# First four steps of the layer stage placed inside the expert stage, and weight remainders made by GpSimd

### What is the reference?

```python
h = layernorm(x) * (1 + ca) + sa;  x = x + ga * L0_attn(h)     # retention
h = layernorm(x) * (1 + cb) + sb;  x = x + gb * L0_ffn(h)      # attention, then 8 dense experts of width 512
# modulation rows of L1
h = layernorm(x) * (1 + ca) + sa;  x = x + ga * L1_attn(h)     # two transformer layers
h = layernorm(x) * (1 + cb) + sb;  x = x + gb * L1_ffn(h)      # attention, then a mixture of 8 experts

# one transformer layer of L1_attn
xl = ln(x, ln1_g, ln1_b);  q, k, v = xl @ wq + bq, xl @ wk + bk, xl @ wv + bv   # q, k rotated
x = x + attention(q, k, v) @ wo
hid = ln(x, ln2_g, ln2_b) @ w1 + b1
x = x + (hid * sigmoid(1.702 * hid)) @ w2
```

### What does the change do?

Steps -2, -1, 0 and 1 of stage C are run on DVE and POOL inside steps 17 and 18 of stage B (`B` is 16), in the slots listed in `C_STEPS`; DVE and POOL enter stage C at step 2, PE and ACT at step 1. SyncE loads the rows of samples 0 to 3 at the end of steps 16 and 18 of stage B. The norm of X waits for its own pair alone, the write of Z also for the first products of the last pair, whose weights lie in that memory. `before_c` waits until the last pair's gated result is made (`y`), not until it is added to X. The remainders of the first feed-forward weights, `w1_lo_c`, are made by POOL in steps 3 and 4, not by DVE in step 3. PE and ACT are changed as DVE and POOL are, except that their `rest` begins at step 1.

```diff
@@ -80,9 +80,9 @@
             behind(i)
 
 
-def pipeline_of_two_layers(lag, step, lead, next_from, next_step):
-
-    for i in range(-lead, 2 * B + lag):
+def pipeline_of_two_layers(lag, step, first, next_from, next_step):
+
+    for i in range(first, 2 * B + lag):
         step(Step(i, layers=2))
         if i >= next_from[0]:
             next_step(i - next_from[0] + next_from[1])
@@ -684,6 +684,7 @@
         SCALE_B = float(D) ** -0.5
         LAG_B = 4
         W2_BEHIND, GATED_BEHIND = 3, 4
+        C_STEPS = {(B + 1, 6): -2, (B + 1, 12): -1, (B + 2, 4): 0, (B + 2, 10): 1}
         h_banks = [banks[k] for k in (3, 4, 5)]
         s_bank = [banks[4] if a == 1 else banks[1] for a in range(B)]
         v_bank = [banks[5] if a == 1 else banks[2] for a in range(B)]
...
@@ -950,10 +951,14 @@
                                         in1=w2_hi[:, j * DF0:(j + 1) * DF0].bitcast(fp32), op=ALU.subtract)\
                     .then_inc(split_done, 1)
 
-        def dve_b(dve):
+        def dve_b(dve, c_step):
             def step(i):
                 norms, atts, outs, turned = (samples(i, lag) for lag in range(4))
                 for k in range(SLOTS_S):
+                    if (i, k) in C_STEPS:
+                        dve.wait_ge(in_c, 48)
+                        dve.wait_ge(prep_c, 4)
+                        c_step(Step(C_STEPS[i, k], layers=2))
                     for a in atts if k == 4 else ():
                         dve.wait_ge(SB["s_mm"], SB.n("s_mm", a + 1))
                         dve.wait_ge(SB["ex"], SB.n("ex", (a - 1) * NT))
...
@@ -1061,10 +1066,14 @@
                     step(i)
             return early, rest
 
-        def pool_b(pool):
+        def pool_b(pool, c_step):
             def step(i):
                 norms = samples(i, 0)
                 for k in range(SLOTS_S):
+                    if (i, k) in C_STEPS:
+                        pool.wait_ge(in_c, 48)
+                        pool.wait_ge(prep_c, 4)
+                        c_step(Step(C_STEPS[i, k], layers=2))
                     m, c = chunk_at(i, k, GATED_BEHIND)
                     if m is not None and c % CH == CH - 1:
                         e = c // CH
...
@@ -1122,13 +1131,23 @@
                         load_gates(m, e)
             for i in range(B + LAG_B):
                 step(i)
-
+                if i == B:
+                    mod_rows_c(sp, 0)
+                    mod_rows_c(sp, 1)
+                if i == B + 2:
+                    mod_rows_c(sp, 2)
+                    mod_rows_c(sp, 3)
+
+        def mod_rows_c(sp, b):
+            sp.wait_ge(SCZ["z"], SCZ.n("z", b - 1))
+            load_rows(sp, mod_row, modb, 1, 0, 2, b, b % 2)
 
         def modulate_dve(dve, S, L, s):
 
             if s.live(-1):
                 norm_apply(dve, L, 2, s.b(-1), s.p(-1), X, used=(S, "za"))
             if s.live(-2):
+                dve.wait_ge(SBP["x"], SBP.n("x", s.b(-2) // 2 + 1))
                 norm_stats(dve, L, 2, s.b(-2), s.p(-2), X)
 
         def modulate_pool(pool, S, L, s, rows):
@@ -1138,6 +1157,7 @@
                 pool.wait_ge(L["xn"], L.n("xn", b * NT + NT))
                 pool.wait_ge(S["z"], S.n("z", b - 1))
                 pool.wait_ge(mod_row[p], (s.half(-1) + rows) * 16 + 16)
+                pool.wait_ge(SBP["h"], SBP.n("h", (PAIRS - 1) * CHUNKS + CH * (b // 2 + 1)))
                 nc.gpsimd.tensor_tensor(out=zm[:, p, :, :], in0=xn[2][:, p, :, :],
                                         in1=modb[:, p, D:2 * D].unsqueeze(1).to_broadcast([128, NT, D]),
                                         op=ALU.mult).then_inc(S["za"], 1)
...
@@ -1269,9 +1292,12 @@
                     pe.wait_ge(L2["h"], L2.n("h", s.b(1) - 3))
                     pe.wait_ge(L["h"], L.n("h", s.b(1)))
                     norm_transpose(pe, L, 0, s.b(1), s.p(1), banks[0])
-            pipeline_of_two_layers(LAG_C, step, 2, D_FROM, d_step)
+            return step, rest
...
+            def rest():
+                pipeline_of_two_layers(LAG_C, step, 1, D_FROM, d_step)
+
             def step(s):
                 if s.i == 2:
                     for l in range(2):
...
@@ -1436,7 +1460,15 @@
                                     op=ALU.mult).then_inc(S["y"], 1)
 
         def pool_c(pool, d_step):
+            def rest():
+                pipeline_of_two_layers(LAG_C, step, 2, D_FROM, d_step)
+
             def step(s):
+                if s.i in (3, 4):
+                    l = s.i - 3
+                    pool.wait_ge(w1_hi_ready, l + 1)
+                    nc.gpsimd.tensor_tensor(out=w1_lo_c[l], in0=col(PACK_C, pc[l], "w1"),
+                                            in1=w1_hi_c[l].bitcast(fp32), op=ALU.subtract).then_inc(w1_lo_ready, 1)
                 if s.live(4):
                     norm_rstd(pool, L2, 1, s.b(4), s.p(4))
                 if s.live(7) and s.layer(7) == 1:
@@ -1445,17 +1477,14 @@
                     norm_rstd(pool, L, 0, s.b(0), s.p(0))
                 if s.layer(-2) == 0 or s.layer(-1) == 0:
                     modulate_pool(pool, SCZ, LCX, first_layer(s), 0)
-            pipeline_of_two_layers(LAG_C, step, 2, D_FROM, d_step)
+            return step, rest
 
         def sp_c(sp):
...
             def gates(s):
                 sp.wait_ge(SCX["y"], SCX.n("y", s.b(0) - 1))
                 load_rows(sp, gate_row, gate, 1, 2, 1, s.b(0), s.p(0))
-            pipeline(sp, 0, shift_and_scale)
+            for b in range(4, B):
+                mod_rows_c(sp, b)
             for b in range(2):
                 mod_rows_d(sp, b)
             pipeline(sp, 0, gates)
@@ -2031,7 +2060,7 @@
             eng.wait_ge(in_b, 32)
 
         def before_c(eng):
-            eng.wait_ge(SBP["x"], SBP.n("x", PAIRS))
+            eng.wait_ge(SBP["y"], SBP.n("y", PAIRS))
             eng.wait_ge(in_c, 48)
             eng.wait_ge(prep_c, 4)
 
...
@@ -2081,14 +2110,14 @@
             nc.gpsimd.memset(epsilons[:, 0, :], EPS_LN).then_inc(half_ready, 1)
             nc.gpsimd.memset(epsilons[:, 1, :], EPS_RMS).then_inc(half_ready, 1)
             pool.wait_ge(half_ready, 3)
-            b_early, b_rest = pool_b(pool)
+            d_step, d_rest = pool_d(pool)
+            c_step, c_rest = pool_c(pool, d_step)
+            b_early, b_rest = pool_b(pool, c_step)
             pool_a(pool, b_early)
             b_rest()
-            before_c(pool)
             pool.wait_ge(in_d, 32)
             pool.wait_ge(prep_d, 2)
-            d_step, d_rest = pool_d(pool)
-            pool_c(pool, d_step)
+            c_rest()
             d_rest()
 
         @block.scalar
...
@@ -2144,14 +2175,14 @@
                                         ALU.add).then_inc(modT_ready, 1)
             dve.wait_ge(modT_ready, 4)
             dve.wait_ge(in_x0, 16)
-            b_early, b_rest = dve_b(dve)
+            d_step, d_rest = dve_d(dve)
+            c_step, c_rest = dve_c(dve, d_step)
+            b_early, b_rest = dve_b(dve, c_step)
             dve_a(dve, b_early)
             b_rest()
-            before_c(dve)
             dve.wait_ge(in_d, 32)
             dve.wait_ge(prep_d, 2)
-            d_step, d_rest = dve_d(dve)
-            dve_c(dve, d_step)
+            c_rest()
             d_rest()
     return nc
 

```

More of the change, by code:

```diff
@@ L1447, in step @@
                     modulate_pool(pool, SCZ, LCX, first_layer(s), 0)
-            pipeline_of_two_layers(LAG_C, step, 2, D_FROM, d_step)
+            return step, rest
         def sp_c(sp):
-            def shift_and_scale(s):
-                sp.wait_ge(SCZ["z"], SCZ.n("z", s.b(0) - 1))
-                load_rows(sp, mod_row, modb, 1, 0, 2, s.b(0), s.p(0))
             def gates(s):
@@ L2099, in _ @@
             act.wait_ge(modT_ready, 4)
+            d_step, d_rest = act_d(act)
+            c_step, c_rest = act_c(act, d_step)
             b_early, b_rest = act_b(act)
@@ L2105, in _ @@
             act.wait_ge(prep_d, 2)
-            d_step, d_rest = act_d(act)
-            act_c(act, d_step)
+            c_rest()
             d_rest()
@@ L2122, in _ @@
             ins.then_inc(mrow_mm, 1)
+            d_step, d_rest = pe_d(pe)
+            c_step, c_rest = pe_c(pe, d_step)
             b_early, b_rest = pe_b(pe)
@@ L2128, in _ @@
             pe.wait_ge(prep_d, 2)
-            d_step, d_rest = pe_d(pe)
-            pe_c(pe, d_step)
+            c_rest()
             d_rest()
```

### Where does the old version spend its time?

The page is one execution under the profiler, slowest core; times in us unless marked ns, Lnnn a source line. Parts: engine busy times, 40 slices in busy tenths (PEclk is TensorE's granted clock), DMA queues, the critical chain, the costliest instruction groups (busy, mean ns, idle before and its releaser), DMA issues.

```text
span 1319.7 us, 25516 instructions
## 1 busy us (share of the span) xinstructions
PE 1198.9 (91%) x7780; PEld 990.0 (75%) x7780; DVE 997.0 (76%) x2940; ACT 942.3 (71%) x2309; POOL 501.9 (38%) x669
## 2 busy tenths in 40 slices
PE   4999878999999999999488999999868998999997
PEld 2899867888888888888357778888666666778886
DVE  4788756767776767667689999999857887577675
ACT  1356336888888888888257889888838988456665
POOL 1355513332332323333544331232255651245555
PEclk7899979999999999999689999999969999889999
DMA  8000003212212222122100000000000000000000
GB/s 293 4 9 10 10 3 143 45 45 42 41 39 43 45 41 44 40 47 53 32 13 14 17 13 1 4 9 8 9 20 18 18 14 1 1 13 19 20 19 26
DMA packets 42615, 42.45 MB, mean 32 GB/s; under 512 B 4320, under 2 KB 41440, under 8 KB 42096
## 3 DMA queue, kind: packets, MB, share of 16 engines
q1 hardware_dynamic: 42480, 40.82, 12.3%
HBM read 38.48 MB, written 2.33 MB: 31 GB/s over the span
## 4 chain that ended last, share of the span: by engine, by line
PE 64%; DVE 12%; issue 12%; POOL 6%; ACT 5%; DMA 1%; POOLq 0%; DVEq 0%; ACTq 0%
PE bank L260 13%; PE bank L261 12%; PE bank L262 12%; PE bank L1255 4%; PE bank L1634 4%; PE bank L1188 2%; POOL w_b L641 2%; DVE w_d L1772 2%; PE bank L1200 2%; PE bank L1211 2%; PE bank L332 2%; PE bank L1265 1%; ACT w_a L1654 1%; DVE st L287 1%; DVE xn L324 1%
## 5 line engine op out<-in xcount | busy, mean ns | idle before, releaser
L1042 DVE TENSOR_TENSOR lo_b<-w_ab,hi_b 128x512 fp32r<-128x512 f32 x256 | 206.2, 808 | 117.1 <-ACT hi_b L917 115.2
L916 ACT ACTIVATE w_ab<-bank,pb 128x512 f32<-128x512 f32 x256 | 176.5, 689 | 48.3 <-PE bank L262 31.0
L1078 POOL TENSOR_TENSOR summed_b<-summed_b,w_b 128x512 f32<-128x512 f32 x56 | 97.4, 1740 | 215.9 <-DVE w_b L1035 215.9
L917 ACT ACTIVATE hi_b<-bank,pb 128x512 fp32r<-128x512 f32 x256 | 174.9, 683 | 0.0
L308 POOL TENSOR_TENSOR ve<-mv,epsilons 128x2 f32<-128x2 f32 x128 | 28.9, 226 | 270.1 <-DVE mv L291 269.8
L260 PE MATMUL bank<-xp_hi,w_hi 128*128 128x512 f32 x256 | 117.6, 459 | 0.0
L1989 POOL TENSOR_TENSOR w_a<-w_a 128x512 f32<-128x512 f32 x64 | 83.0, 1296 | 87.8 <-ACT w_a L1728 87.4
L260 PE MATMUL bank<-hi_b,w_hi 128*128 128x512 f32 x256 | 101.9, 398 | 0.7 <-DVE lo_b L1042 0.7
L261 PE MATMUL bank<-xp_lo,w_hi 128*128 128x512 f32 x256 | 101.6, 397 | 0.0
L262 PE MATMUL bank<-xp_hi,w_lo 128*128 128x512 f32 x256 | 101.3, 396 | 0.0
L261 PE MATMUL bank<-lo_b,w_hi 128*128 128x512 f32 x256 | 100.8, 394 | 0.0
(11 more groups left out here) (275 smaller groups left out, 3537.4 us busy)
## 6 DMA issues: line engine op xcount, KB each, us to landing
G_b<-gates SPq DMA_DIRECT2D x128, 128.0 KB, 4.0
pw<-in_pw SPq DMA_DIRECT2D x1, 4096.0 KB, 14.1
gate<-modrow SPq DMA_DIRECT2D x64, 64.0 KB, 2.9
modb<-modrow SPq DMA_DIRECT2D x32, 128.0 KB, 2.9
X<-in_x SPq DMA_DIRECT2D x4, 512.0 KB, 10.9
out<-X SPq DMA_DIRECT2D x8, 256.0 KB, 2.9
pd<-in_pd SPq DMA_DIRECT2D x1, 1993.0 KB, 10.1
pa<-in_pa SPq DMA_DIRECT2D x1, 1921.5 KB, 10.3
```

The lines of the kernel that those rows point to most:

```text
L916: nc.scalar.activation(r_b[:, g % 3, :], h_banks[g % 3][:, :], ACT.Relu, bias=bias)
L917: nc.scalar.activation(hi_b[:, c % 4, :], h_banks[g % 3][:, :], ACT.Relu, bias=bias)\
L1042: nc.vector.tensor_tensor(out=lo_b[:, c % 4, :], in0=r_b[:, (m * CHUNKS + c) % 3, :], in1=hi_b[:, c % 4, :].bitcast(fp32), op=ALU.subtract)\
L1078: nc.gpsimd.tensor_tensor(out=summed_b[m % 2], in0=src, in1=gated_b[:, e % 2, :], op=ALU.add).then_inc(SBP["s"], 1)
```

### What were the times without the change?

| what | value |
|---|---|
| time, median of 3 runs | 1317.11 us (1313.64 to 1318.54) |
| profiled execution, own time | 1321.44 us |
| its span | 1319.7 us |
| mean granted clock of PE | 0.956 of full speed |
| PE busy | 1198.9 us, 91% of the span |
| DVE busy | 997.0 us, 76% |
| ACT busy | 942.3 us, 71% |
| POOL busy | 501.9 us, 38% |
| PE busy from 620 to 630 us | 10.00 of 10 us, granted clock 1.00 |
| PE busy from 635 to 640 us | 1.11 of 5 us, granted clock 0.58 |
| PE busy from 640 to 645 us | 0.00 of 5 us, granted clock 0.50 |
| PE and DVE busy from 645 to 650 us | 1.58 and 4.35 of 5 us |
| PE and DVE busy from 700 to 740 us | 36.51 and 36.78 of 40 us, granted clock 1.00 |

### Faster or slower?

Change in run time: -0.52%.

The changed kernel takes 1312.48 us (median of 14 runs, 1307.86 to 1315.76), the kernel before 1319.88 us (14 runs, 1313.64 to 1322.42). The ratio is 0.9948, 95% interval 0.9936 to 0.9960, so the change brings 6.9 us (5.3 to 8.4).

What follows compares the result with a forecast made beforehand. The prediction took PE's wait at the handover from experts to layers as the bound; -9.7 - 1.0 + 0.3 + 2.0 = -8.4 us took 1317.1 to 1308.7, say 1309 us, range 1302 to 1315.5.

Steps and rivals of the forecast that it cites:

- PE's idle stretch before its first transpose falls away: Handover from expert stage to layers: with four steps done earlier, PE waits only for the gated result, saving 9.7 us.
- The late row delays the last sum by 2 us: End of expert stage: POOL stands until about 631.5 us for sample 2's row, so the last sum ends about 2 us later.
- DVE's backlog stalls PE by 0.3 us: Expert stage: about 1 to 2.5 us of norm work at each of four DVE slots, counted as 0.3 us of PE stall.
- Weight remainders off DVE: Start of layer stage: 2.35 us of remainders leave DVE ahead of its first score maximum; about 1 us should show.
- The sum: Handover terms added: -9.7 - 1.0 + 0.3 + 2.0 = -8.4 us, said to reach the end of the kernel.
- The way to the other side: Last two expert steps: PE stalls several us, sums delay 6 or more; about 1321 us. Within 0.5% 0.29, slower 0.06.

### Why was the prediction right in direction, and which of its terms were off?

The main cause of the outcome is one gain and one loss at the same place. The gain: PE no longer stands idle between the last gated result and its first transpose for the layers, 9.7 us. The loss: the last gated result itself comes 5.3 us later than it did, because GpSimd stands for 7.57 us in the fourth of the steps moved, waiting for the scale and shift row of sample 2, with three expert sums behind it. The fourth step also shortens the start-up of the layer stage by 0.8 us. At the eleventh sample the change is 5.2 us ahead. With only that row issued one step earlier, the gated result was back at 4.02 us after PE's last expert product (9.30 in the change), and the kernel took 1305.69 us, 0.9902 of the time before instead of 0.9948. With the fourth step alone taken out again the gated result came at 3.56 us, though the other three were still in the expert stage, so it is this wait and not the norm work that made it late.

- **PE's idle stretch before its first transpose falls away, -9.7 us.** Right. In the changed kernel the gated result was made at 641.12 us and the transpose began at 641.17.
- **The late row delays the last sum by 2 us.** The mechanism was right, the size was not: 5.3 us. The prediction let GpSimd stand until 631.5 us on the time axis of the kernel before; it stood until 632.72, which with the 2.1 us by which this execution ran ahead is 634.8. Two things were under-counted. The row was issued at 627.17 (629.3 on the old axis), about 0.7 us later than the prediction's 631.5 - 2.9 implies. And it took 5.3 us to land, not the 2.9 of the median row. It was issued right behind two loads of gate rows of 128 KB, which is the likely reason: behind such a pair of loads a row took 5.3 us here, 5.1 in the kernel without the fourth step, and 4.5 and 4.2 in the kernel with the row early, but 3.0 us at 639.30 in the kernel before, where no other load had been issued for 12 us. No run has this row on an empty queue. The Trainium skill, page "DMA: Bandwidth & Descriptors", section "Queues, rings and completion order", says that each DMA engine consumes the descriptors of a ring in order; the 5.3 against 3.0 us agree with that.
- **DVE's backlog stalls PE by 0.3 us.** It did not in the change: the stretch from the seventh gated result to the last product took 33.94 us, against 33.95 before. It did in the kernel with the row of sample 2 issued earlier, 34.24 us, and again not with the fourth step taken out, 33.94. A likely reason is that GpSimd's long wait left DVE alone in the last slots, where its subtractions are then shorter; no run isolates this.
- **Weight remainders off DVE, -1.0 us.** This step failed. With the remainders alone put back on DVE the first score maximum came 0.6 us later, but from PE's first transpose for the layers to the eleventh sample (the start-up of the stage) that kernel took 116.90 us, and the three others with the remainders on GpSimd and the same work 116.45 to 117.28. So by these traces the term is 0.45 us at most, and may be nothing: the clock granted to PE in the first 30 us of that stretch differs among them from 0.73 to 0.81, and three kernels with the same work there differ by 0.8 us. The start-up did get 0.8 us shorter than before the change (117.28 against 118.10), but that is the fourth step: with it alone taken out, and the remainders still on GpSimd, the start-up took 118.18 us, at the same clock (0.72 to 0.74 in the first 30 us of all three). The term looked right in the sum for another reason than the one given.
- **The sum.** Terms as measured: -9.7 + 5.3 + 0.0 - 0.8 = -5.2 us at the handover, where -8.4 was forecast. The 0.8 is the shorter start-up, not the remainders. The times say 6.9 us (5.3 to 8.4); the 5.2 us of the traces lie at the lower edge of that, and the other 1.7 us have no place at the handover. That rest stays open: in six profiled executions the work ahead of the change, which is the same in all, began its first gated result anywhere from 276.87 to 279.76 us, so one pair of traces can't place it. That the forecast of 8.4 us lies near the measured 6.9 is therefore in part luck: at the handover, which is what the prediction adds up, it was 3.2 us too high, and the size of the late sum (5.3 against 2.0 us) is enough for all of it.
- **The way to the other side**, several microseconds of stall in the expert stage and sums later by 6 us or more, so that nothing is gained, was wrong for PE, whose products lost nothing, and close for the sums, which came 5.3 us later. By the ledger, another 5 us of wait would have left nothing of the gain.

### What carries over to other kernels?

When work is moved ahead of a boundary, follow the in-order queue that feeds it, not only the engines that do it: here SyncE could issue the row only after loads that wait for the end of the stage, and a prefetch that is needed early must stand early in that queue. An engine with much idle time (GpSimd, 39% busy) still sets the end when it blocks in front of work on the path; put nothing there that can wait for a transfer. And take the landing time from transfers that have the same company in the queue, not from the median of the form.

### What did the runs show of the hardware?

DVE and GpSimd slowed each other more than I had counted. In the changed kernel three subtractions `lo_b` in a row took 1.88 us while GpSimd stood still, and 2.96 us while it worked: there the first took 0.66 us and the other two 1.24 and 1.23. GpSimd's product of 128x256 took 1.31 us in that stretch, and 0.72 alone:

```profile
616.05 1.31 POOL L1161 TENSOR_TENSOR w_d<-xn,modb 128x256 f32<-128x256 f32 x1
616.10 2.96 DVE L1047 TENSOR_TENSOR lo_b<-w_ab,hi_b 128x512 fp32r<-128x512 f32 x3
...
626.17 1.88 DVE L1047 TENSOR_TENSOR lo_b<-w_ab,hi_b 128x512 fp32r<-128x512 f32 x3
```

The mean of `lo_b` from 600 to 631 us rose from 820 ns (24 of them) to 901 ns (23):

```profile
L1042 DVE TENSOR_TENSOR lo_b<-w_ab,hi_b 128x512 fp32r<-128x512 f32 x24 | 19.6, 820 | 9.9 <-ACT hi_b L917 9.8
```

```profile
L1047 DVE TENSOR_TENSOR lo_b<-w_ab,hi_b 128x512 fp32r<-128x512 f32 x23 | 20.0, 901 | 1.5 <-ACT hi_b L918 1.2
```

The first of these groups is of the kernel before, the second of the changed one; the last column shows the slack that paid for the moved work, 9.9 us of waiting for ACT that became 1.5. A pair of norm applications, 0.60 us alone (at 622.55), took 1.57 us beside a sum of GpSimd:

```profile
602.19 1.70 POOL L1087 TENSOR_TENSOR summed_b<-summed_b,w_b 128x512 f32<-128x512 f32 x1 [1.89 <-DVE w_b L1040]
602.66 1.57 DVE L324 TENSOR_SCALAR xn<-X,mv,rs 128x128 f32<-128x128 f32 x2
```

The Trainium skill, page "SBUF — State Buffer", section "Who interferes with whom", says that a DVE instruction with two SBUF inputs contends with a GpSimd instruction that reads SBUF. The longer `lo_b` agrees with it. The same section of the Trainium skill says that `tensor_scalar` can enter modes in which it takes the shared ports, when its operands meet their conditions. The norm application is such an instruction, and its 1.57 us agree, though the mode it ran in stands in no row.
